# Cross attention and a quantised ffn: sums of squares by Gram matrices, and work moved between the engines

**Trace summary.** One profiled execution on the slowest core, in us unless ns is written; L12 is line 12 of the kernel. 1 busy time (PEld: TensorE's weight loads), 2 busy tenths in 40 slices (PEclk: granted clock), 3 DMA queues, 4 the chain that ended last, 5 costly groups with the idle time before them and its releaser, 6 DMA issues. The chain is left out here.

```text
span 3317.8 us, 87435 instructions
## 1 busy us (share of the span) xinstructions
PE 2699.7 (81%) x33324; PEld 1940.1 (58%) x33324; DVE 2138.0 (64%) x3786; ACT 1548.0 (47%) x2686; POOL 1588.9 (48%) x1643
## 2 busy tenths in 40 slices
PE   2888888888858888866777769999999999995665
PEld 1677777767622222223566657888887888784332
DVE  4888888888857788847577744444444444444786
ACT  2555555655526677731333323333333333332665
POOL 1878888887722233223222225454545454551333
PEclk9899999999966799979899979999999999997666
DMA  3000000000022233300000000000000000000000
GB/s 116 1 1 0 0 0 0 0 0 0 1 62 72 79 90 90 89 12 8 25 25 25 25 13 7 5 7 6 7 6 6 6 7 6 7 2 27 13 19 19
DMA packets 94067, 73.28 MB, mean 22 GB/s; under 512 B 17314, under 2 KB 88354, under 8 KB 93218
## 3 DMA queue, kind: packets, MB, share of 16 engines
q1 hardware_dynamic: 93860, 70.14, 6.9%
HBM read 51.76 MB, written 17.04 MB: 21 GB/s over the span
## 5 line engine op out<-in xcount | busy, mean ns | idle before, releaser
L1319 DVE TENSOR_REDUCE x_mx<-x_ps 128x2 f16<-128x512 f32 x512 | 333.4, 682 | 68.8 <-PE x_ps L1383 66.1
L1288 ACT ACTIVATE x_e<-x_ps 128x512 f32<-128x512 f32 x512 | 292.4, 596 | 64.8 <-PE x_ps L1387 45.9
L1662 ACT ACTIVATE x_sq<-x_ps 128x512 f32<-128x512 f32 x256 | 152.3, 596 | 311.9 <-PE x_ps L1801 305.1
L1383 PE MATMUL x_ps<-x_k,x_q 32*128 32x256 f16 x1024 | 204.6, 303 | 77.7 <-ACT x_e L1288 43.9
L103 PE MATMUL a_ps<-ln_xha,a_wq 128*128 128x128 f16 x1024 | 180.9, 222 | 51.6 <-ACT a0v L605 44.3
L1383 PEld LDWEIGHTS x_ps<-x_k,x_q 32*128 32x128 f16 x1024 | 57.6, 94 | 276.6 <-DVE x_mx L1319 136.3
L103 PE MATMUL x_ps<-x_chi,x_w 128*128 128x128 f16 x1024 | 201.6, 222 | 14.4 <-ACT x_rkb L1683 7.5
L1387 PE MATMUL x_ps<-x_q,x_k 32*128 32x256 f16 x1024 | 205.9, 304 | 1.7 <-ACT x_e L1288 1.4
L554 POOL TENSOR_TENSOR a_w<-a_qsw,a_tab 128x512 f32<-128x512 f32 x128 | 176.9, 1382 | 58.3 <-ACT a_qsw L615 56.8
L104 PE MATMUL x_ps<-x_clo,x_w 128*128 128x128 f16 x1024 | 200.9, 221 | 0.0
L105 PE MATMUL x_ps<-x_chi,x_w 128*128 128x128 f16 x1024 | 200.8, 221 | 0.0
(11 more groups left out here) (343 smaller groups left out, 9406.3 us busy)
## 6 DMA issues: line engine op xcount, KB each, us to landing
x_q<-x_q_rows SPq DMA_DIRECT2D x32, 256.0 KB, 2.8
x_k<-x_k_rows SPq DMA_DIRECT2D x32, 256.0 KB, 3.1
a_stage<-in_x_w SPq DMA_DIRECT2D x32, 256.0 KB, 2.6
x_vt<-in_ctx_v SPq DMA_DIRECT2D x32, 144.0 KB, 2.3
x_all<-in_x SPq DMA_DIRECT2D x8, 512.0 KB, 7.5
x_cf<-in_ctx SPq DMA_DIRECT2D x32, 128.0 KB, 2.1
x_q_rows<-x_xhl SPq DMA_DIRECT2D x32, 128.0 KB, 1.7
x_k_rows<-x_chl SPq DMA_DIRECT2D x32, 128.0 KB, 1.8
```

The lines of the kernel that those rows point to most:

```text
L1288: act.activation(e[:, u % ES].rearrange("p c n -> p (c n)"), s2_ps(u), ACT.Exp, scale=XT ** -0.5).then_inc(e_ready, 1)
L1319: dve.reduce_max(mx[:, p % 2, c:c + 2], s1_ps(u), AX).then_inc(mx_ready, 1)
L1383: return pe.matmul(s1_ps(u)[:, c], q[r, p % 4, g, c * P:(c + 1) * P], k[r, p % 4, g], start=True, stop=True)
```

**Starting point.**

| | before |
|---|---|
| median of three executions | 3296.5 us |
| the profiled execution, its own time | 3319.54 us |
| its span | 3317.8 us |
| TensorE matmul busy | 2699.7 us (81%) |
| VectorE busy | 2138.0 us (64%) |
| ScalarE busy | 1548.0 us (47%) |
| GpSimd busy | 1588.9 us (48%) |
| mean granted TensorE clock | 0.919 |
| bias rows, start of the first load and of the next block's first load | 1934.02 and 1943.48 us |
| cross attention, TensorE's transposition of the normalised x in two successive tiles | 2307.17 and 2339.20 us |
| cross attention, the 32 fp32 products of 64 columns that make the scores | 2.13 us together |
| load of the ffn's weights, in 3020 to 3040 us | 109 GB/s on average |
| ffn, start of the gate's evacuation in three successive tiles | 3152.52, 3160.12, 3167.55 us |

**Computes.**

```python
# layer 1, cross attention; x is 64 x 64 tokens of 256, 16 heads of 128, INNER = 2048
def rms_norm(x, scale, eps=1e-6):
    ms = jnp.mean(jnp.square(x), axis=-1, keepdims=True)
    return x * jax.lax.rsqrt(ms + eps) * scale
q = rms_norm(x @ q_w + q_b, nq_s).reshape(B, S, H, D)
k_img = rms_norm(img_ctx @ ki_w + ki_b, nki_s).reshape(B, -1, H, D)
v_img = (img_ctx @ vi_w + vi_b).reshape(B, -1, H, D)
out = sdpa(q, k_img, v_img).reshape(B, S, INNER) @ o_w + o_b   # the text context is empty
# layer 1, ffn; I = 704; _ste rounds each row to 127 steps of its largest value
xq = _ste(x, axis=-1)
gate_up = jnp.einsum('bsh,oh->bso', xq, _ste(w_gate_up, axis=-1))
gate, up = (gate_up[..., :I], gate_up[..., I:])
hq = _ste(jax.nn.silu(gate) * up, axis=-1)
return jnp.einsum('bsi,oi->bso', hq, _ste(w_down, axis=-1))
```

**Change tried.** In cross attention the bias matmuls and the block that prepared their rows are gone. At the start of the stage TensorE multiplies the transposed weights, loaded in four pieces, into a Gram matrix each for keys and queries, with the weights times the bias as a further column. For each tile TensorE multiplies the token rows by the Gram matrices (18 fp16 matmuls), VectorE multiplies the result with the rows themselves (`squares`), and GpSimd adds the two halves. VectorE evacuates the keys and adds their bias, ScalarE evacuates the queries with scale and bias in four activations a group. The sums and the key factors are computed between groups of projections of the tile before.

In the ffn ScalarE applies Silu instead of Sigmoid and GpSimd's product of gate and up is gone; the quantising of x goes from two activations of ScalarE to three operations of GpSimd; the result is scaled by ScalarE out of PSUM and then multiplied and added to x by GpSimd, where VectorE did both in two operations.

```diff
-def bias_rows(m, jobs, tag):
...
+GRAM = 2 * P + 1
+GRAM_SCALE = WS * WS / (HEADS * HD)
+GRAM_PIECES = 4
...
+            n = 2 * HEADS // GRAM_PIECES * GRAM
+            for i in range(GRAM_PIECES):
+                if i >= 2:
+                    sp.wait_ge(wt_used, i - 1)
+                sp.dma_start(wt[:, i % 2].rearrange("p h n -> p (h n)"), d["x1_wt"][:, i * n:(i + 1) * n]).then_inc(wt_in[i % 2], 16)
...
-            def sum_squares(t, i):
-                for g in range(1, 4):
-                    pool.wait_ge(act_left, 12 * t + 4 * i + g + 1)
-                    if g > 1:
-                        pool.wait_ge(sum4_ready, 3 * (2 * t + i) + g - 1)
-                    pool.tensor_tensor(sum4[:, :], sq[:, 0, :] if g == 1 else sum4[:, :], sq[:, g, :],
-                                       ALU.add).then_inc(sum4_ready, 1)
-                pool.wait_ge(sum4_ready, 3 * (2 * t + i) + 3)
-                halves = sum4[:, :].rearrange("p (a n) -> p a n", a=2)
-                pool.tensor_tensor(sum2[:, :, :].rearrange("p a n -> p (a n)"), halves[:, 0], halves[:, 1], ALU.add).then_inc(sum2_ready, 1)
-                pool.wait_ge(sum2_ready, 2 * t + i + 1)
+            def add_chunks(t):
+                pool.wait_ge(z_ready, t + 1)
                 wait_used(pool, ss_ready, t, 1)
-                pool.tensor_tensor(sums[:, i, :], sum2[:, 0, :], sum2[:, 1, :], ALU.add).then_inc(sums_ready, 1)
+                pool.tensor_tensor(zs[:, :, :], z[:, :, 0], z[:, :, 1], ALU.add).then_inc(zs_ready, 1)
...
-            def square(t, e):
-                act.wait_ge(proj_ready, 12 * t + e + 1)
-                summed = max(e % 4, 1)
-                if e >= 4:
-                    act.wait_ge(sum4_ready, 6 * t + summed)
-                else:
-                    wait_used(act, sum4_ready, t, 1, 6, 3 + summed)
-                act.activation(sq[:, e % 4, :], ps[:, bank(e), :], ACT.Square).then_inc(act_left, 1)
+            def rows_wide(t):
+                wait_used(act, z_ready, t, 1)
+                act.copy(xt[:, :, :].rearrange("p c s -> p (c s)"), ln.tp[:, 0:DM]).then_inc(xt_ready, 1)
+            def query_leave(t, g):
+                act.wait_ge(proj_ready, 12 * t + 4 + g + 1)
+                wait_used(act, at_.sc_ready, t, 1)
+                for h in range(4):
+                    i = 4 * g + h
+                    last = act.activation(q[:, i, :], ps[:, bank(4 + g), h * P:(h + 1) * P], ACT.Identity,
+                                          scale=q_scale[:, i:i + 1], bias=q_bias[:, i:i + 1])
+                last.then_inc(q_left, 1)
...
+            def key_factor_rows(t):
+                act.wait_ge(rkp_ready, t + 1)
+                wait_used(act, at_.sc_left, t, 1)
+                act.copy(rkb[:, :], rkp_ps).then_inc(rkb_ready, 1)
...
-            def leave(t, e):
-                dve.wait_ge(act_left, 12 * t + e + 1)
+            def key_leave(t, g):
+                dve.wait_ge(proj_ready, 12 * t + g + 1)
                 wait_used(dve, at_.sc_ready, t, 1)
-                g = e % 4
-                src = ps[:, bank(e), :].rearrange("p (h s) -> p h s", s=P)
-                if e >= 4:
-                    ins = dve.tensor_tensor(q[:, 4 * g:4 * g + 4, :], src, spread(qk_scale[:, 4 * g:4 * g + 4], P), ALU.mult)
-                else:
-                    ins = dve.tensor_copy(k[:, 4 * g:4 * g + 4, :], src)
-                ins.then_inc(dve_left, 1)
+                src = ps[:, bank(g), :].rearrange("p (h s) -> p h s", s=P)
+                dve.tensor_tensor(k[:, 4 * g:4 * g + 4, :], src, spread(k_bias[:, 4 * g:4 * g + 4], P), ALU.add).then_inc(k_left, 1)
+            def squares(t, p):
+                dve.wait_ge(gram_ready, t + 1)
+                dve.wait_ge(xt_ready, t + 1)
+                wait_used(dve, zs_ready, t, 1)
+                for j, rows in enumerate((cf[:, p], xt)):
+                    for c in range(KC):
+                        last = dve.scalar_tensor_tensor(z[:, j, c], gram_ps[:, j, c], g2[:, j, c:c + 1], rows[:, c],
+                                                        ALU.add, ALU.mult)
+                last.then_inc(z_ready, 1)
...
+                    dve.wait_ge(xt_ready, t + 2)
                     ln.low(dve, t + 1, 1 - p)
                 dve.wait_ge(at_.sc_ready, t + 1)
                 dve.wait_ge(rkb_ready, t + 1)
@@ -1758,31 +1782,27 @@
                 dve.wait_ge(at_.sc_left, t + 1)
                 at_.take_max(dve)
                 if has_next:
-                    leave(t + 1, 0)
+                    key_leave(t + 1, 0)
                 if before:
                     at_.low(dve, t - 1, 0)
+                if has_next:
+                    squares(t + 1, 1 - p)
+                    key_leave(t + 1, 1)
                 at_.denominator(dve, ch, t)
                 if has_next:
-                    leave(t + 1, 1)
-                    leave(t + 1, 2)
+                    key_leave(t + 1, 2)
                 if before:
                     at_.low(dve, t - 1, 1, not has_next)
                 if has_next:
-                    leave(t + 1, 3)
-                    leave(t + 1, 4)
+                    key_leave(t + 1, 3)
                 if further(t):
                     ln.stats(dve, ch, t + 2, p)
                 if has_next:
-                    leave(t + 1, 5)
+                    variances(t + 1)
                 if before:
                     at_.add(dve, t - 1, bo[:, :])
-                if has_next:
-                    leave(t + 1, 6)
-                    leave(t + 1, 7)
                 if further(t):
                     ln.normalise(dve, t + 2, p)
-                if has_next:
-                    variances(t + 1)
             over_tiles(dve, head, step)
...
-            def project_heads(t, p, e, w, bias, operand):
+            def project_heads(t, p, e, w, operand):
                 g = e % 4
                 for h in range(4):
                     cols = slice((4 * g + h) * HD, (4 * g + h + 1) * HD)
                     out = ps[:, bank(e), h * P:(h + 1) * P]
                     for c in range(KC):
-                        mm3(pe, out, (w[0][:, c, cols], w[1][:, c, cols]), operand(p, c), c == 0, False)
-                    last = pe.matmul(out, bias[:, cols], m.onesh[:, :], start=False, stop=True)
+                        last = mm3(pe, out, (w[0][:, c, cols], w[1][:, c, cols]), operand(p, c), c == 0, c == KC - 1)
...
+            def weight_products():
+                per = HEADS // (GRAM_PIECES // 2)
+                for i in range(GRAM_PIECES):
+                    j, first = i * per // HEADS, i * per % HEADS == 0
+                    low, high = g_ps[j]
+                    pe.wait_ge(wt_in[i % 2], 16 * (i // 2 + 1))
+                    for h in range(per):
+                        w = wt[:, i % 2, h, :]
+                        start, stop = first and h == 0, not first and h == per - 1
+                        pe.matmul(high[:, 0:GRAM], w[:, 0:P], w, start=start, stop=stop)
+                        last = pe.matmul(low[:, 0:P + 1], w[:, P:2 * P], w[:, P:GRAM], start=start, stop=stop)
+                    last.then_inc(wt_used, 1)
+            def gram(t, p):
+                pe.wait_ge(ln.xl_ready, t + 1)
+                pe.wait_ge(xt_ready, t + 1)
+                for j, operand in enumerate((context, ln.operand)):
+                    part = lambda i: (gh[:, j, i], gl[:, j, i])
+                    mm3(pe, gram_ps[:, j, 0], part(0), operand(p, 0), True, False)
+                    mm3(pe, gram_ps[:, j, 0], part(1), operand(p, 1), False, True)
+                    last = mm3(pe, gram_ps[:, j, 1], part(2), operand(p, 1), True, True)
+                last.then_inc(gram_ready, 1)
...
+                front(0, 0, range(2))
+                pe.wait_ge(bias_var_set, 1)
+                front(0, 0, range(2, 3))
+                weight_products()
+                pe.wait_ge(gl_ready, 2)
+                gram(0, 0)
+                front(0, 0, range(3, 6))
+                sums_of_squares(0)
+                front(0, 0, range(6, 10))
+                key_factors(0)
+                front(0, 0, range(10, 12))
...
+                    pe.wait_ge(rkb_ready, t + 1)
                     at_.transpose(pe, t - 1, at_.x_done)
                 else:
                     pe.wait_ge(bo_set, 1)
                 if has_next:
-                    pe.wait_ge(act_left, 12 * (t + 1))
+                    pe.wait_ge(v_left, 4 * (t + 1))
                     ln.transpose(pe, t + 1, 1 - p)
-                key_factors(t)
-                if has_next:
                     front(t + 1, 1 - p, range(1))
                 scores(t)
                 if has_next:
@@ -1880,7 +1936,8 @@
                 if before:
                     at_.values(pe, t - 1, 1 - p, 0)
                 if has_next:
-                    front(t + 1, 1 - p, range(2, 4))
+                    gram(t + 1, 1 - p)
+                    front(t + 1, 1 - p, range(2, 3))
                 if before and has_next:
```

(126 more changed lines are left out.)

140 lines of the change are left out of this document (86 added, 54 removed).

**After the run.** Faster: a run takes 1.5% less time than it did.

| | before | after |
|---|---|---|
| median of four executions | 3299.57 us (3295.22 to 3303.43) | 3243.95 us (3242.32 to 3266.93) |
| ratio to before | | 0.9849, 95% interval 0.982 to 0.9878 |
| the profiled execution, its own time | 3319.54 us | 3244.57 us |
| its span | 3317.8 us | 3242.8 us |
| mean granted TensorE clock | 0.919 | 0.937 |

The account below looks back on a forecast made before the run. The prediction took TensorE to bound cross attention and VectorE the ffn, where a GpSimd ring would take over. Sum: 3296.5 - 38 (cross attention tiles) + 10 (its head) - 21 (ffn) = 3247 us, range 3222 to 3272.

Parts of the forecast that it names:

- TensorE bounds cross attention: Cross attention: TensorE hardly waits; removing 32 bias matmuls per tile, 0.056 us each, saves 1.8 us.
- 18 Gram matmuls cost 1.0 us: Cross attention tiles: the change adds 18 Gram matmuls of 128 columns per tile, costing 1.0 us.
- Moving the key factors: Cross attention tiles: the key-factor matmul moves to where its chain is covered, giving back about 0.45 us.
- So 1.2 us a tile, 38 us: Cross attention: net gain of about 1.2 us on each of 31 tiles, 38 us less.
- nothing GpSimd lost was on the path: Cross attention: the sums of squares taken from GpSimd were not on the path, so removing them gains nothing.
- The head costs 10 us more: Head of cross attention: weight load 20 us, fp32 products 13 us mostly behind it, then casts; net 10 us more.
- the block of the bias rows: Head of cross attention: the separate block preparing the bias rows goes, worth about 10 us.
- a ring through GpSimd: Ffn tiles: GpSimd's operations, ScalarE's normalisation and VectorE's scale take 6.8 us against 7.5; 21 us less over 30 tiles.
- Before, VectorE sets the ffn's tile: Ffn before: VectorE busy all but 0.6 us of 7.5; losing that and 0.9 us, it alone would allow 5.6 us.
- The slowest way, 3325 us: Whole kernel: ffn ring 8.2 us (21 us more), head 30 us more, new waits eat matmul savings; slower had chance 0.06.
- The waits that could have eaten the matmuls: Cross attention, part of the slowest case: new waits at the Gram and output projection eat the matmuls saved.

**Why the prediction was right.**

The forecast was 3247 us (3222 to 3272), the kernel takes 3243.95. **The main cause of the gain is fewer matmuls on an engine that hardly ever paused.** In cross attention TensorE was busy 972 of 1019 us. With the 32 bias matmuls of a tile left out of the kernel before, and nothing else touched, the step from tile to tile fell from 31.92 to 30.12 us, and 31 tiles took 963.5 us instead of 1018.3. The whole change, which puts 18 Gram matmuls in their place and moves one copy, takes 968.8 us. This is 49.6 of the 50.3 us that the stages gained; the ffn's 16.3 us about pay for the longer head of cross attention and the longer way between the stages, 15.4 us together. The forecast's number is nearer than its steps are. Step by step:

- *TensorE bounds cross attention, and a 128-column matmul costs 0.056 us, not the 0.22 us of its own row.* Held: 32 x 0.056 = 1.78 us, and 1.80 was measured with them left out. TensorE works on several matmuls at once, so the distance between two starts is the price.
- *18 Gram matmuls cost 1.0 us.* Held, as a remainder: the kernel before without its bias matmuls steps at 30.12 us, the earlier key factors give back 0.57, so 1.1 us are left in the 30.66 of after for the Gram matmuls and whatever else changed.
- *Moving the key factors gives back about 0.45 us.* Held, a little low: with them moved back to the start of the tile the step grew by 0.57 us.
- *So 1.2 us a tile, 38 us.* The step within a turn fell by 1.26 us, but the 31 steps gained 49.6. Two things were not in the sum. The first step gained 6.3 us (32.95 to 26.68). TensorE's wait in it for GpSimd's sums of squares fell from 4.9 to 3.3 us, and its waits for evacuations and the sequencer from 2.8 to 0.4:

```profile
PE x_ps L1835 <- POOL x_sums L1617: 4.9, 1, 4.9
```

```profile
PE x_ps L1879 <- POOL x_zs L1598: 3.3, 1, 3.3
```

  With the bias matmuls left out of the kernel before, this step still took 32.71 us, so matmuls didn't set it. The statement that nothing GpSimd lost was on the path missed for this one tile. Part of the 6.3 us is the clock, granted at 0.90 in this step before and at 0.94 after; the same step of the same code took 26.68 us at 0.94 in one trace and 28.06 at 0.88 in another. And over the 28 steps of the loop the excess above the shortest fell from 29.3 to 23.0 us. About half of this is the clock too: two steps of before took 35.46 and 35.60 us at a granted clock of 0.95, where its other steps with the jump took 33.75 to 34.14 at 1.00, and after has no such step.
- *The head costs 10 us more.* Measured +12.7 us, so the sum was nearly right, and partly by luck: the forecast had the load of the weights as the bound, 20 us, and the fp32 products, 13 us by the pace of the scores, mostly behind it. It was the other way round. TensorE never waited for the load, and the products took 21 us. In the trace of after one head's pair, the last, and the first Gram matmul, which waits for the casts (start us, us):

```profile
1944.66 0.60 PE L1859 MATMUL x_ps<-x_wt 128*128 128x257 f32 x2
1945.10 0.38 PE L1860 MATMUL x_ps<-x_wt 128*128 128x129 f32 x2
1947.04 0.23 PE L103 MATMUL x_ps<-x_chi,x_gh 128*128 128x128 f16 x1 [1.56 <-DVE x_g L1760]
```

  One head has 386 columns and takes 0.66 us, so 32 take 21 us, 1.7 ns a column against the 1.04 of the scores (2.13 us for 2048, with a stationary operand of 64 columns and not 128). The load came in four pieces of 1028 KB, each landed in 5.7 us. With a quarter of the heads loaded and multiplied the head of the stage took 53.2 us instead of 67.5. What the block of the bias rows was worth, put at 10 us, no run shows by itself.
- *In the ffn a ring through GpSimd (quantise, add, norm, then ScalarE's normalisation and VectorE's scale) becomes the bound, 6.8 us a tile instead of 7.5.* The mechanism held: with one 0.73 us operation of GpSimd left out a tile took 6.19 us instead of 7.01. The size missed by 0.2 us, and the stage gained 16.3 us instead of 21. That it came so near is partly luck, as the terms named for the ring (five operations of 0.7 us, 1.2 and 1.5) add up to 6.2 us and not to 6.8. In the trace quantising took 0.61 us an operation and the addition to x 1.26 us on average, and the steps from one operation to the next add some 0.7 us that no term stood for.
- *Before, VectorE sets the ffn's tile, busy all but 0.6 us; alone it would then allow 5.6 us.* Misread: in 3100 to 3280 us of before it was busy 144.3 of 180 us, so idle for 1.5 us of a tile of 7.46: 0.6 us for GpSimd's product, 0.4 for ScalarE's normalised x, the rest between its own operations. And 7.5 less 0.6 and 0.9 is 6.0 us. Neither figure was a bound in after. No run shows alone what set the tile before.
- *The slowest way, 3325 us.* Its terms, 21 us in the ffn, 30 us in the head and nothing saved by the matmuls, add up to 3348 us. None of the three came.
- *The waits that could have eaten the matmuls* (at the Gram, at the output projection) did not come: over 767 us of the loop TensorE waited for nothing but its own sequencer (who waited for what: total, times, longest us):

```profile
PE x_ps L105 <- issue: 16.0, 12, 1.6
PE x_ps L395 <- issue: 2.9, 7, 0.6
```

The misses cancel: 11.6 us more in the tiles of cross attention, against 2.7 in its head, 2.7 between the stages and 4.7 in the ffn. That the kernel took 3243.95 us where 3247 was said is in this part luck. The stages sum to -50.3 us and the medians to -55.6. The 5 us between them lie within the interval of the ratio, 40 to 59 us. They may be the clock in unchanged stages, since eight traces of kernels that are the same up to the last addition ahead of cross attention reach it between 1905.9 and 1930.6 us; no run shows it.

**What to carry to other kernels.**

Where one engine is busy without pause, count its instructions at the distance between their starts, and ask of every helper matmul whether an engine with idle time can do the same while it evacuates: without the 32 tiny matmuls a tile, and with 18 in their place, the tiles gained 49.6 us, against 12.7 us more at the head, where the Gram matrices are made once. When work moves to an idle engine, follow the ring it closes: GpSimd was busy two thirds of the ffn and still set its tile, since each operation of the ring waits for the one before. Take an unchanged stage of both traces before comparing totals; here one differed by 23 us, at a granted clock of 0.85 against 0.93.

**What the runs showed of the hardware.**

**The jump of a loop on TensorE costs time in the turns in which instructions are read, and the code ahead of the loop changes which these are.** Over the stage, the excess of the loop's 28 steps over the shortest, and the blocks on the instruction queue, were:

| kernel | excess | blocks | where they are read |
|---|---|---|---|
| before | 29.3 us | 134 | 9 in every turn |
| after | 23.0 us | 134 | 9 in every turn |
| before without its bias matmuls | 28.1 us | 61 | 9 from each of 5 long steps on, else none |
| after with a quarter of the weight products at the head | 5.6 us | 70 | from each of 6 steps on, the ones with an excess |

The last two rows show it best. In the kernel without bias matmuls nine blocks were read in 2116.01 to 2211.44 us, which begins with a step of 35.03 us, and none in 2211.44 to 2301.97, where the step with the jump took 30.27 us, 0.15 over the shortest. The price of a reading is not fixed: TensorE's stop was 3.2 to 3.6 us in this kernel and 1.7 to 2.2 before, and each of the five long steps ran at a granted clock of 0.91 to 0.95, which by itself can be 1.7 to 3.4 of the 4.7 to 6.1 us that they took longer (an estimate from these clocks). The kernel with a quarter of the weight products has the loop of after behind a head with 48 fewer product calls, and its jumps cost 17 us less, as much as the whole ffn half of the change brought. Why a turn reads its instructions again or not is open. The Trainium skill, Runtime: NRT & Kernel Launch, section Instruction fetch mechanics, says that a taken branch whose target is not among the pages at hand has to fetch them by DMA before it goes on. The turns with blocks on the queue and a stop, and those with neither, agree with it.

**VectorE and GpSimd hold each other up when both work on SBUF.** In the ffn of after, GpSimd's addition of the result to x took 1.26 us on average; without company an addition of this size took 0.73 us. In one tile it ran from 3103.45 to 3104.60 us, over the end of VectorE's product of `f_up` and `f_sig`, both in SBUF, which ran from 3102.90 to 3104.01 us. With the multiplication by the scales left out, the addition came earlier and took 0.73 us, and the small operations behind it got the delay, as this power, which took 0.55 us in after:

```profile
L256 POOL TENSOR_TENSOR ln_rstdf<-ln_vef,mhalf 128x1 f32<-128x1 f32 x28 | 23.1, 823 | 2.2
L2405 POOL TENSOR_TENSOR x_all<-x_all,f_yt 128x256 f32 (+1 forms) x28 | 20.4, 728 | 0.0
```

The other way round, VectorE's normalisation of x in cross attention took 936 ns before, beside GpSimd's sums of squares:

```profile
L266 DVE TENSOR_SCALAR ln_xnx<-x_all,ln_mvx,ln_rstdx 128x256 f32 x27 | 25.3, 936 | 0.0
```

and 407 ns in after, where GpSimd is idle at that point (the other changes of this stage don't touch this operation):

```profile
L266 DVE TENSOR_SCALAR ln_xnx<-x_all,ln_mvx,ln_rstdx 128x256 f32 x28 | 11.4, 407 | 0.0
```

The Trainium skill, SBUF — State Buffer, section Who interferes with whom, says that the two engines share a pair of ports; that a VectorE operation with two inputs in SBUF contends with a GpSimd operation that reads SBUF, and one in a two-port mode contends with it too; and that whichever issues first holds the pair for its whole length while the other is blocked. The traces agree in that each engine was held up by an operation of the other that had begun before it. They don't show whether VectorE's normalisation ran in a two-port mode, and the delay of the addition, 0.42 us, was less than the 0.56 us for which it lay beside VectorE's product.
